# A graph network's row sums on TensorE: products of finished blocks placed between a row's tiles

**Profiler page.** One profiled execution on the slowest core, in us unless ns is written; L12 is line 12 of the kernel. 1 busy time (PEld: TensorE's weight loads), 2 busy tenths in 40 slices (PEclk: granted clock), 3 DMA queues, 4 the chain that ended last, 5 costly groups with the idle time before them and its releaser, 6 DMA issues.

```text
span 3723.3 us, 32707 instructions
## 1 busy us (share of the span) xinstructions
PE 2699.0 (72%) x11584; PEld 2137.4 (57%) x11584; DVE 1858.8 (50%) x4129; ACT 315.5 (8%) x718; POOL 1910.6 (51%) x2021
## 2 busy tenths in 40 slices
PE   0000058988889888888898578887888887788878
PEld 0000046766767676666676456666666666666666
DVE  7999974443444344344345523343433343343348
ACT  5100040000000000000003540000000000000017
POOL 2000026666666666666662066666666666666630
PEclk9555579898988888999989788989988989998889
DMA  9900026666666666666664966666666666666648
GB/s 280 329 0 0 0 85 189 206 202 204 202 204 200 202 203 200 209 200 204 210 200 155 333 200 205 205 204 205 206 203 204 203 202 202 207 203 204 209 143 256
DMA packets 269684, 714.70 MB, mean 192 GB/s; under 512 B 39840, under 2 KB 130604, under 8 KB 269514
## 3 DMA queue, kind: packets, MB, share of 16 engines
q0 software_dynamic: 166944, 591.18, 52.0%
q1 hardware_dynamic: 102570, 121.33, 10.3%
HBM read 619.67 MB, written 92.69 MB: 191 GB/s over the span
## 4 chain that ended last, share of the span: by engine, by line
PE 65%; DVE 15%; issue 12%; DMA 2%; another core or an unknown queue 2%; SPq 2%; ACT 1%; DVEq 0%; POOL 0%; ACTq 0%
PE agg_ps L586 51%; PE mm_ps L611 6%; DVE work L900 4%; DVE work L901 4%; PE mm_ps L698 2%; PE mm_ps L615 2%; PE tr_ps L596 2%; DMA rows<-in_x 1%; PE tr_ps L598 1%; DVE work L1096 1%; DMA acc<-in_x 1%; SPq L414 1%; DVE work L1102 0%; DVE work L1280 0%
## 5 line engine op out<-in xcount | busy, mean ns | idle before, releaser
L515 POOL DMA_INDIRECT rows<-node_rows,src_all x1998 | 1889.6, 946 | 1644.2 <-issue 491.1
L586 PE MATMUL agg_ps<-rows,work 128*128 128x257 f32 (+1 forms) x7992 | 2067.2, 412 | 310.0 <-issue 253.5
L586 PEld LDWEIGHTS agg_ps<-rows,work 128*128 128x128 f32 x7992 | 1618.6, 207 | 719.7 <-issue 485.3
L1128 DVE SCALAR_TENSOR_TENSOR acc<-agg_ps,in_first,acc 128x257 f32 (+1 forms) x222 | 107.6, 485 | 1718.5 <-remote 967.0
L611 PE MATMUL mm_ps<-sum_major,w_a 128*128 128x128 f32 x1568 | 268.4, 294 | 104.7 <-issue 97.1
L1096 DVE TENSOR_TENSOR work<-code_all,lane_ps 128x1280 f32<-128x1280 f32 x222 | 328.1, 1478 | 2.5 <-issue 2.5
L611 PEld LDWEIGHTS mm_ps<-sum_major,w_a 128*128 128x128 f32 x1568 | 227.9, 198 | 147.2 <-issue 113.6
L541 PE MATMUL lane_ps<-checks,ones 128*128 128x12 f32 x2 | 0.6, 378 | 359.6 <-DVE checks L983 359.6
L1102 DVE TENSOR_TENSOR work<-lane_all,lane_ps 128x512 f32<-128x512 f32 (+1 forms) x444 | 253.7, 613 | 0.0
L735 ACT ACTIVATE bn_root<-bn_var 128x2 f32<-128x2 f32 x3 | 0.6, 203 | 2885.8 <-DVE bn_var L1069 2885.8
L541 PEld LDWEIGHTS lane_ps<-checks,ones 128*128 128x128 f32 x2 | 0.5, 310 | 360.1 <-DVE checks L983 360.1
(11 more groups left out here) (197 smaller groups left out, 1010.1 us busy)
## 6 DMA issues: line engine op xcount, KB each, us to landing
node_rows<-acc SPq DMA_DIRECT2D x136, 260.0 KB
rows<-node_rows,src_all POOLq DMA_INDIRECT x1998
node_rows<-acc SPq DMA_DIRECT2D x27, 910.0 KB
node_rows<-acc SPq DMA_DIRECT2D x136, 130.0 KB
acc<-in_x SPq DMA_DIRECT2D x13, 896.0 KB, 10.9
rows<-in_x SPq DMA_DIRECT2D x13, 896.0 KB, 7.1
out<-acc SPq DMA_DIRECT2D x13, 896.0 KB
acc<-in_x SPq DMA_DIRECT2D x1, 768.0 KB
```

Of the source, the lines that this page charges most:

```text
L515: pool.indirect_dma_start(tile_rows(k, 0, ROWS_OF[t] * DP), None, tables[layer][:, :], bass.IndirectOffsetOnAxis(src_all[:, g * T + t:g * ...
L586: mm = pe.matmul(agg_ps[g % 2][:, 0:width], hot[:, unit * P:(unit + 1) * P], tile_rows(k, row, width), start=(t == 0 and n == 0), stop=(t ...
L1128: dve.scalar_tensor_tensor(to, agg_ps[g % 2][:, 0:width], lanes[:, g:g + 1], to, ALU.mult, ALU.add).then_inc(sums_added, 1)
```

**Timings so far.**

| | before |
|---|---|
| time, median of 3 runs (lowest to highest) | 3726.72 us (3724.93 to 3730.71) |
| profiled execution: own time, span | 3725.13 us, 3723.3 us |
| TensorE matmul busy | 2699.0 us (72%) |
| VectorE busy | 1858.8 us (50%) |
| GpSimd busy | 1910.6 us (51%) |
| granted TensorE clock, mean | 0.855 |
| row sums (L586), matmuls, busy | 7992, 2067.2 us |
| gathers (L515), busy, mean | 1998, 1889.6 us, 946 ns |
| first products (L611), matmuls, busy | 1568, 268.4 us |
| chain that ended last: PE, DVE, issue | 65%, 15%, 12% |

**Computes.**

```python
h = jnp.maximum(_layernorm(x, axis=-1), 0.0)
# _L0_gnn_ref:
h = _batchnorm(h, g0, b0)
for W1, b1, gamma, beta, W2, b2 in layers:      # two layers
    agg = jax.ops.segment_sum(h[src], dst, num_segments=n)
    h = h + agg
    h = jax.nn.relu(_batchnorm(h @ W1 + b1, gamma, beta))
    h = jax.nn.relu(h @ W2 + b2)
out = x + h
```

**Modification.** For rows 2 to 109 the first product of row g-2's block is called ahead of tile 6 (the seventh) and the transposes of row g-1's block ahead of tile 8 (the ninth), inside the row's loop; `beside` and its use for the last row existed already. Rows 0, 1 and 110 stay as they were.

```diff
-                        if g < NR - 1:
+                        if g < 2:
                             sum_row(g)
+                        elif g < NR - 1:
+                            sum_row(g, {6: lambda: first_products(g - 2), 8: lambda: completes(g - 1)})
                         else:
                             sum_row(g, {1: lambda: completes(NR - 2), 2: lambda: first_products(NR - 3),
                                         4: lambda: first_products(NR - 2)})
                         if layer == 0 and g == PAIR_GROUPS - 1:
                             shift_product()
-                        if 2 <= g < NR - 1:
-                            first_products(g - 2)
-                        if 1 <= g < NR - 1:
-                            completes(g - 1)
+                        if g == 1:
+                            completes(0)
```

**Effect.** The kernel needs nearly the same time, 0.21% more.

The changed kernel takes 3734.3 us (median of 28 runs, 3727.34 to 3744.44) against 3726.79 us of the kernel before (28 runs, 3721.85 to 3731.55): 1.0021 of before, 95% interval 1.0015 to 1.0026. It is slower by 7.5 us. The profiled execution took 3727.87 us with a span of 3726.0 us, at the low end of its runs, so the trace shows where TensorE's time shifted better than it shows the whole 7.5 us.

What follows compares the result with a forecast made beforehand. The prediction took the walks to be paced by the gather loop and ring space, not TensorE's work. It summed -22 us for moved work and +11 us for VectorE waits to -11 us: 3715 us, range 3680 to 3746 us.

Steps and rivals of the forecast that it cites:

- how much earlier the question comes, and what that costs: First product in both walks: asks VectorE 1.4 us earlier; some 28 sum_major waits grow 0.4 us each, +11 us.
- a gap among the single-row tiles: Last three tiles of a row: matmuls need 1.4 us but issue over 3.75 us, hiding moved work; -22 us.
- TensorE's load hardly sets the pace: Both walks: about 13 us per row despite different TensorE load, so a tenth of 218 us moved counts, -22 us.
- The rival told as the strongest: sum_major waits: VectorE often late, all 28 grow 1.4 us, nothing hidden; +39 us, 3766 us; chance of slower 0.23.

**Why the prediction was wrong.**

It said 3715 us, a gain of 11 us; the kernel became 7.5 us slower, 3734.3 us.

**The main cause: TensorE asks for VectorE's copy before it is made.** The first product of a finished block needs the block's transposed sums, which VectorE copies out of PSUM. Ahead of the seventh tile TensorE comes for them before they are there: its matmuls wait 97 us for that copy by the profile's names, against 6.5 us before, and 200 us against 14 us if all products are counted that start within 0.1 us of the copy's end. With the copies put ahead of VectorE's making of one-hot matrices, and the work on TensorE left in its new place, the named waits were 25 us and the time 0.9992 of before (0.9983 to 1.0001) instead of 1.0021. The same reordering of VectorE in the kernel before gave 0.9995 (0.9986 to 1.0004), so it is not VectorE's order by itself. With the product asked for three tiles earlier still, the kernel took 3858.7 us, 1.0363 of before. What is not shown is a price per microsecond: with the first product moved alone, three quarters of the waits were there (153 us) and the time was 1.0004 (0.9995 to 1.0013).

**The step that failed: how much earlier the question comes, and what that costs.** The prediction let the question come 1.4 us earlier, the time of the last three tiles' matmuls, and put the cost at 28 waits that grow by 0.4 us each, +11 us. Three terms of it were mis-sized.

- VectorE makes the copy only after it has added the row that came last, and so after that row's last matmul. Work moved from behind the row into it makes that matmul later, so the time from this release to the question in the next row shrinks by the three tiles and by the moved work too: 1.3 + 1.11 = 2.4 us in layer 1. In layer 0 a block's product and transposes take 1.90 + 0.68 = 2.58 us, not the 1.11 us read in layer 1, which makes 3.9 us (both are estimates from the records at the full clock).
- The copy was ready before the product started by only 3.5 us in layer 0 and 2.6 us in layer 1, in the median of the kernel before. Few waits before a change do not show that there is slack; here they hid that the slack was about as large as the move. In the changed kernel the median is 0.06 us in both layers.
- The release is itself uneven: in the kernel before, VectorE begins to add a row on average 4.0 us (layer 0) and 5.8 us (layer 1) after the modelled end of the row's last matmul, and in one row of twenty 10.8 us and 13.1 us or more after. The copy is done some 5 us behind that start.

There were also more of them: 42 waits are named after the change and 109 products waited by the copy's end, where the prediction had 28. So the named waits grew by 91 us, eight times the 11 us, and the waits counted by the copy's end by 187 us; only 7.5 us reached the end.

**The other step that failed: a gap among the single-row tiles.** The prediction took these tiles to be waited for at the pace of the gathers, 1.25 us each, with room for the moved work, and put -22 us on it. No such gap existed. Of the 7992 matmuls of the row sums only three waited for a gather in the kernel before, 48.5 us in all, of which 46.4 us is one wait. The trace's packets, matched to the gathers in their order, put a tile's landing on average 9 to 12 us before TensorE takes it, single-row tiles too. TensorE is behind the gathers and not waiting for them, so moving work among the tiles fills nothing, and GpSimd's waiting stayed (384.5 us before, 382.2 us after, in 1100 us of layer 1).

**Half right: TensorE's load hardly sets the pace.** The prediction read this from equal paces in two layers with different load, and said that ring space and gathers set it. The first half held: with every first product computed twice, some 290 us of added TensorE work cost 37 us. The reason is another one. TensorE's stream has pauses that the profile books as "issue", 253.5 us in front of the row sums alone, and they shrink when work or a wait is added: 310.0 us of idle time in front of the row sums before, 244.4 us after the change, 194.6 us with doubled products, 72.8 us with the product three tiles earlier. All idle time in front of matmuls from the start of the first walk to the end of the second (526 to 3613 us) was 504 us before and 530 us after, although 187 us of waiting had come in; this fits the small loss, but what the pauses are was not tested. It is not free without limit: with the product three tiles earlier, layer 0 had no pauses of the row sums left, and that walk became 112 us longer.

**The rival told as the strongest** was that VectorE is often late, each wait grows by the whole 1.4 us and nothing is hidden. It had the direction and the place, VectorE's copy, but VectorE is late because its release comes late. Its waits were too few, and that nothing is hidden was wrong: 3766 us is too much by 32 us.

What stays open: the first product moved alone cost 0.04% (interval -0.05 to 0.13%), the transposes alone nothing, and the two together 0.21%. Their interaction was not explained. By the one profile of each, layer 0 is where it lies: its walk took 1474.2 us before, 1479.2 us with both moved, 1475.2 and 1474.4 us with one of them, and 1471.1 us with both moved and the copies first. That is also the layer in which more work is moved and fewer pauses stood (79.4 us of "issue" before the row sums from 560 to 1960 us, 148.2 us in layer 1 from 2260 to 3560 us). But this rests on one run of each, and the runs of the changed kernel alone lie between 3727.34 and 3744.44 us. Nor was it tried what makes the pauses.

**What to carry to other kernels.**

Before work on one engine is moved ahead, look up by how much its input is ready before it is used, as a spread over many rows and not as the waits seen so far: an engine that rarely waits may be standing just behind the point where it would. Count the move from the event that releases the input: if the moved work now stands ahead of that event, the input comes later too. And read the length of what is moved in every stage; here it was 2.58 us in one layer and 1.11 us in the other. If the input comes from another engine, reorder that engine first; here that was the difference between 0.21% slower and no loss. And a gap is filled only where the trace shows one in the rows of that very place: if the data lies there long before it is used, work put among its users hides nothing.

**What the runs showed of the hardware.**

VectorE hears of a finished row much later than the matmul records end. In one row of the changed kernel the last matmul record is over by about 2918 us of the span, and VectorE's add of that row, released by TensorE, starts at 2928.05 us; a gather of GpSimd that waited for the same row's eighth tile starts at 2928.10 us. The lateness goes with TensorE's pauses. With doubled products, from 560 to 1960 us, VectorE's add starts on average 0.22 us behind the row's modelled end in the 84 rows with no pause close by, and 7.3 us behind it in the 21 others (a pause within 6 us before the row's end, or between it and the add). The records' ends are modelled; the Trainium skill, "Perfetto Trace Analysis", section "Tensor Engine Instruction (MATMUL, LD_WEIGHTS)", says that TensorE's end is computed from the instruction's size and that the semaphore update follows it, unseen. The trace agrees with the direction; 10 us is far more than one would put down to it without having looked.

TensorE's pauses are not at the waits. They come between the two passes of a product too, where nothing is waited for, in stretches that begin 17 to 21 us apart on average in the walks before and after the change, and within such a stretch the groups of matmuls start about 0.71 us or a multiple of it apart: at 2923.60, 2925.02 and 2926.42 us in one stretch of the changed kernel, steps of 1.42 and 1.40 us. What sets them was not tested.

The granted clock moved with how steadily TensorE was fed, in layer 0 at least. As a mean over 560 to 1960 us it was 0.90 before, 0.95 with doubled products and 0.87 with the product three tiles earlier:

```profile
560.00:1960.00 1400.00, 1325.21 (x6335) 1074.00 (x6334) 591.02 (x1480) 0.22 (x2) 890.08 (x942) 0.95 0.64 200
```

```profile
560.00:1960.00 1400.00, 1187.29 (x4919) 936.64 (x4919) 545.96 (x1389) 0.20 (x1) 838.85 (x888) 0.87 0.63 188
```

The first line is the doubled products', the second that of the product three tiles earlier. Work added to TensorE came with a higher clock there and waits added to it with a lower one. In layer 1 (2260 to 3560 us) it was 0.90 before, 0.90 with doubled products and 0.87 with the product three tiles earlier. That fits added work that was cheap (37 of some 290 us) and long waits that were dear (130 us), but how much of either is the clock's was not measured apart.
